# Column loads, tile-wise statistics and double-buffered rows around the first normalisation after the edge phase

**Profiler page.** One profiled execution on the slowest core, in us unless ns is written; L12 is line 12 of the kernel. 1 busy time (PEld: TensorE's weight loads), 2 busy tenths in 40 slices (PEclk: granted clock), 3 DMA queues, 4 the chain that ended last, 5 costly groups with the idle time before them and its releaser, 6 DMA issues.

```text
span 1604.5 us, 33379 instructions
## 1 busy us (share of the span) xinstructions
PE 1343.2 (84%) x5731; PEld 813.2 (51%) x5732; DVE 846.5 (53%) x2548; ACT 422.0 (26%) x1310; POOL 604.7 (38%) x651
## 2 busy tenths in 40 slices
PE   2778887788898799888986289894999789997998
PEld 1544554455565566556664156563444444445555
DVE  8567665665666566655662579625400330014755
ACT  2412222223233333333332122211100420014432
POOL 3267657777777677656566400000000000000000
PEclk7599999999999999999998699996999999999999
DMA  3434334444444444434345200001000000001000
GB/s 88 134 108 129 103 95 131 131 131 131 130 131 132 117 124 124 120 93 114 102 116 95 64 1 1 1 0 32 0 0 0 0 1 0 0 0 52 14 26 26
DMA packets 44123, 112.13 MB, mean 70 GB/s; under 512 B 11570, under 2 KB 24761, under 8 KB 44013
## 3 DMA queue, kind: packets, MB, share of 16 engines
q0 software_dynamic: 28224, 94.76, 21.9%
q1 hardware_dynamic: 15789, 16.15, 3.5%
HBM read 105.11 MB, written 5.76 MB: 69 GB/s over the span
## 4 chain that ended last, share of the span: by engine, by line
PE 45%; issue 30%; DVE 10%; DMA 4%; DVEq 4%; POOL 2%; ACTq 1%; ACT 1%; POOLq 0%; SPq 0%
PE bank L1572 15%; PE bank L1567 8%; DMA mid<-h_table,slots 4%; PE bank L1598 4%; PE bank L1844 3%; PE bank L1727 3%; DVEq L358 2%; DVE low L910 2%; DVE low L907 2%; PE bank L1717 2%; POOL mid L513 2%; PE bank L1825 1%; PE bank L1648 1%; PE bank L1879 1%; DVE stats L599 1%
## 5 line engine op out<-in xcount | busy, mean ns | idle before, releaser
L513 POOL DMA_INDIRECT mid<-h_table,slots x578 | 554.6, 960 | 279.5 <-ACT slots L1208 154.4
L1572 PE MATMUL bank<-mid,rows 128*100 x1424 | 439.8, 392 | 0.0
L818 DVE TENSOR_SCALAR mid<-rows,low 128x500 bf16<-128x500 uint16 x712 | 262.5, 369 | 262.3 <-PE bank L1567 172.5
L1567 PE MATMUL bank<-mid 128*128 128x500 bf16 x712 | 276.0, 388 | 96.6 <-SPq L409 48.9
L1572 PEld LDWEIGHTS bank<-mid,rows 128*100 128x100 f32 x1424 | 232.5, 172 | 97.0 <-issue 28.0
L1798 PE MATMUL bank<-adj,mid 125*128 (+1 forms) x1200 | 257.2, 376 | 10.4 <-DVE mid L990 9.8
L820 DVE SCALAR_TENSOR_TENSOR rows<-node_no,dst_of,low 128x100 f32 (+1 forms) x712 | 227.4, 319 | 21.2 <-PE bank L1572 6.7
L1208 ACT ACTIVATE slots<-src_of (+1 forms) x578 | 118.2, 205 | 324.4 <-PE bank L1572 246.7
L1798 PEld LDWEIGHTS bank<-adj,mid 125*128 (+1 forms) x1200 | 116.8, 97 | 150.3 <-DVE mid L990 10.1
L1567 PEld LDWEIGHTS bank<-mid 128*128 x712 | 70.3, 99 | 178.5 <-issue 147.9
L496 POOL TENSOR_TENSOR rstd<-veps,half 125x4 f32 (+1 forms) x20 | 20.2, 1010 | 323.4 <-DVE veps L607 323.4
(11 more groups left out here) (295 smaller groups left out, 1464.9 us busy)
## 6 DMA issues: line engine op xcount, KB each, us to landing
mid<-h_table,slots POOLq DMA_INDIRECT x578, 2.9
h_table<-adj SPq DMA_DIRECT2D x5, 560.0 KB
X<-in_x SPq DMA_DIRECT2D x5, 448.0 KB
out_dram<-X SPq DMA_DIRECT2D x5, 448.0 KB
mid<-in_L_ffn_w SPq DMA_DIRECT2D x2, 1024.0 KB
rows<-in_L_gnn_basis SPq DMA_DIRECT2D x1, 1024.0 KB
adj<-in_L_ffn_eW SPq DMA_DIRECT2D x1, 512.0 KB
adj<-in_L_ffn_eb SPq DMA_DIRECT2D x1, 500.0 KB
```

Of the source, the lines that this page charges most:

```text
L513: pool.indirect_dma_start(ring[:, u, :], None, h_table, bass.IndirectOffsetOnAxis(slots[:, u:u + 1], 0)).then_inc(gathered[u], 16)
L818: nc.vector.tensor_scalar(hot_key[:, base + u, :], key_win[:, deep, :], key_of[:, c], None, ALU.is_equal).then_inc(key_hot, 1)
L1567: mm(bank[deep][:, 0:KEYS], ring_bytes[:, bass.ds(at[u] + 4 * D, 2 * P)].bitcast(BF16), hot_key[:, base + u, :], start=new and u == 0, sto ...
L1572: mm(bank[3 + deep][0:BW, 0:D], hot_rel[:, base + u, :], ring_bytes[:, bass.ds(at[u], 4 * D)].bitcast(F32), start=new and u == 0, stop=Tru ...
```

**Starting point.**

| | before |
|---|---|
| median of runs | 1611.19 us |
| the profiled execution's own time | 1606.15 us |
| its span in the profile | 1604.5 us |
| PE, DVE, ACT, POOL busy | 84%, 53%, 26%, 38% of the span |
| gathers (L513) on POOL | 578, 554.6 us busy |
| chain that ended last | PE 45%, issue 30%, DVE 10%, DMA 4% |

**Task.**

```python
x = x + L0_gnn(layernorm(x), src, dst, edge_type)   # sum over edges of x[src] @ W[type], + x @ loop_weight + bias
xn = layernorm(x)                                   # per node: (x - mean) / sqrt(var + 1e-5)
weights = xn @ wr + br                              # one gate number per node
sel = the 1249 nodes of the largest weights
y = (gelu(xn[sel] @ w1 + b1) @ w2 + b2) * weights[sel]
x = x + xn + scatter(y, sel)
...                                                 # a GIN layer and a mixture of experts follow
```

**Change tried.** The 15 column loads are issued by SP, after the basis loads and ahead of the count of landed gathers, in place of POOL after the gathers. `add_sum` takes each tile's statistics in the edge phase. After the last tile DVE computes the five groups' variances at once, and POOL the five powers; the rows are normalised into two buffers, `nrm` and `nrm_odd`. PE transposes a group before it multiplies the group ahead of it by the gate's weights, with two sets of PSUM banks. `WB`, `wr_rep` and `rank_tri` lie elsewhere in SBUF, and two masks are made ahead of the gathers. The four engines' loops over the groups are unrolled.

```diff
 # SP, after the loads of basis and bias_row
+            col(b1_col[:, :], "L0_ffn_b1", p=P)      # sp.dma_start(...).then_inc(ld_small, 16)
...
+            sp.dma_start(br_col[:, :], a["L0_ffn_br"].partition_broadcast(P)).then_inc(ld_small, 16)
             sp.wait_ge(rng_ok, 1)
             laps = sp.value_load(rounds[0:1, 0:1], min_val=1, max_val=NGRP * PAD // RING)
 # POOL, after the gathers
-            col(b1_col[:, :], "L0_ffn_b1", p=P)      # pool.dma_start(...), 15 loads
...
-            with pool.Fori(0, G) as g:
-                ln_root(g, 1)
+            for g in range(G):
+                pool.wait_ge(ln_var, g + (G + 1))
+                ts = slice(g * TG, (g + 1) * TG)
+                pool.tensor_tensor(rstd[:, ts], veps1[:, ts], half[0:TP, 0:TG], ALU.pow).then_inc(ln_rstd, 1)
 # DVE, add_sum(t), in the edge phase
                 nc.vector.tensor_tensor(xt, xt, bank[7][0:TP, 0:D], ALU.add).then_inc(agg_read, 1)
+                dve.wait_ge(agg_read, t + 2)
+                nc.vector.bn_stats(stats[:, 0, :], xt).then_inc(st_ok, 1)
+                dve.wait_ge(st_ok, t + 1)
+                dve.wait_ge(mv_ok, t + 1)
+                nc.vector.bn_aggr(mv[:, 0, :], stats[:, 0, :]).then_inc(aggr_ok, 1)
+                dve.wait_ge(aggr_ok, t + 1)
+                nc.vector.tensor_copy(mv1[:, bass.ds(t, 1), :].rearrange("p a n -> p (a n)"), mv[:, 0, :]).then_inc(mv_ok, 1)
 # DVE, after the last tile
+            def normalise_rows(g):
+                rows_of = (nrm, nrm_odd)[g % 2]
+                if g == 0:
+                    dve.wait_ge(ln_rstd, 2 * G)
+                if g > 1:
+                    dve.wait_ge(ln_t, g + G)
+                    dve.wait_ge(dve_order, order.at(order.k - 1))
+                for j in range(TG):
+                    t = g * TG + j
+                    nc.vector.tensor_scalar(rows_of[:, j, :], X[:, t, :], means[:, t:t + 1], rstd[:, t:t + 1],
+                                            ALU.subtract, ALU.mult).then_inc(ln_nrm, 1)
...
+            for g in range(G):
+                ts = slice(g * TG, (g + 1) * TG)
+                nc.vector.tensor_scalar(veps1[:, ts], mv1[:, ts, 1], EPS, None, ALU.add).then_inc(ln_var, 1)
+            link(nc.vector.tensor_copy(means[:, :], mv1[:, :, 0]))
             dve.wait_ge(ld_small, 16 * 15)
-            ln_stats(0, 1)
-            with dve.Fori(0, G - 1) as g:
-                order.enter(g, LN_STEPS + 1)
-                ln_stats(g + 1, 1)
-                normalise_rows(g)
...
+            for g in range(G):
+                x_complete = normalise_rows(g)
 # PE (ACT's take_rows and take_gates go in the same order)
-            with pe.Fori(0, G) as g:
-                ln_transposes(g, 1, g * KD + KD * G)
...
+            turn_rows(0)
+            for g in range(1, G):
+                turn_rows(g)          # 8 transposes into bank[4 * (g % 2) + k]
+                gate_rows(g - 1)      # XT of the group before, times wr_rep, into bank[2]
+            gate_rows(G - 1)
```

More of the change, by code:

```diff
@@ L164, in gnn_ffn_kernel @@
         rstd = sb("rstd", [TP, NT])
+        mv1 = sb("mv1", [TP, NT, 2])
+        veps1 = sb("veps1", [TP, NT])
         br_col = sb("br_col", [P, 1])
@@ L227, in gnn_ffn_kernel @@
         nrm = low.anew(4100).take(TG * D, TP).rearrange("p (t d) -> p t d", t=TG)
+        nrm_odd = low.anew().take(TG * D, TP).rearrange("p (t d) -> p t d", t=TG)
         ring = mid.anew().take(RING * ROW).rearrange("p (u n) -> p u n", u=RING)
@@ L251, in gnn_ffn_kernel @@
         mid.anew()
-        WB = mid.take(N)
         w1 = mid.take(KD * H).rearrange("p (k n) -> p k n", k=KD)
         w2 = mid.take(HM * D).rearrange("p (k n) -> p k n", k=HM)
-        wr_rep = mid.take(KD * P).rearrange("p (k n) -> p k n", k=KD)
         b2_rows = mid.take(D, TP)
-        rank_tri = mid.take(TP, TP)
+        WB = mid.anew(RING * ROW).take(N)
         low.anew()
@@ L260, in gnn_ffn_kernel @@
         rank_tmp = [low.take(N // 4, TP, U8) for _ in range(2)]
+        wr_rep = low.take(KD * P).rearrange("p (k n) -> p k n", k=KD)
+        rank_tri = low.take(TP, TP)
         diag = hT[0:TP, 0:5, :].rearrange("p a n -> p (a n)")
@@ L330, in gnn_ffn_kernel @@
         xr_ok = sem("xr_ok")
+        st_ok, aggr_ok, mv_ok = sem("st_ok"), sem("aggr_ok"), sem("mv_ok")
         limits_ok, pads_ok = sem("limits_ok"), sem("pads_ok")
@@ L402, in _, with col @@
             sp.dma_start(bias_row, a["L0_gnn_bias_param"].unsqueeze(0)).then_inc(ld_w0, 16)
+            def col(dst, name, **kw):
+                sp.dma_start(dst, a[name].rearrange("(m p) -> p m", **kw)).then_inc(ld_small, 16)
+            col(b1_col[:, :], "L0_ffn_b1", p=P)
+            for i, name in enumerate(("L1_gnn_g0", "L1_gnn_b0", "L1_gnn_b1a", "L1_gnn_g1", "L1_gnn_bt1",
+                                      "L1_gnn_b2a", "L1_gnn_g2", "L1_gnn_bt2")):
+                col(gin_col[:, i, :], name, p=P)
+            col(sb1_col[:, :], "L1_ffn_sb1", p=P)
+            col(sb2_col[:, :], "L1_ffn_sb2", p=P)
+            sp.dma_start(eb1_col[:, :], a["L1_ffn_eb1"].rearrange("e p -> p e")).then_inc(ld_small, 16)
+            sp.dma_start(eb2_col[:, :], a["L1_ffn_eb2"].rearrange("(q e) p -> (e p) q", e=2)).then_inc(ld_small, 16)
+            sp.dma_start(wr_col[:, :], a["L0_ffn_wr"].rearrange("(k p) o -> p (k o)", p=P)).then_inc(ld_small, 16)
+            sp.dma_start(br_col[:, :], a["L0_ffn_br"].partition_broadcast(P)).then_inc(ld_small, 16)
             sp.wait_ge(rng_ok, 1)
@@ L504, in _ @@
                 ln_root(g, 0)
+            pool.memset(tri[:, :], 1.0).then_inc(consts, 1)
+            pool.memset(earlier[:, :], 1.0).then_inc(consts, 1)
+            pool.wait_ge(consts, 20)
+            pool.affine_select(out=tri[:, :], in_=tri[:, :], compare_op=ALU.is_gt, fill=0.0,
+                               base=0, pattern=[[-1, TP]], channel_multiplier=1).then_inc(consts, 1)
+            pool.affine_select(out=earlier[:, :].rearrange("p (t e j) -> p t e j", t=TG, e=NE),
+                               in_=earlier[:, :].rearrange("p (t e j) -> p t e j", t=TG, e=NE),
+                               compare_op=ALU.is_gt, fill=0.0, base=0,
+                               pattern=[[0, TG], [1, NE], [-1, NE]], channel_multiplier=0).then_inc(consts, 1)
             pool.wait_ge(rng_ok, 1)
@@ L514, in _ @@
                                             bass.IndirectOffsetOnAxis(slots[:, u:u + 1], 0)).then_inc(gathered[u], 16)
-            pool.memset(tri[:, :], 1.0).then_inc(consts, 1)
-            pool.memset(earlier[:, :], 1.0).then_inc(consts, 1)
-            pool.wait_ge(consts, 20)
-            pool.affine_select(out=tri[:, :], in_=tri[:, :], compare_op=ALU.is_gt, fill=0.0,
-                               base=0, pattern=[[-1, TP]], channel_multiplier=1).then_inc(consts, 1)
-            pool.affine_select(out=earlier[:, :].rearrange("p (t e j) -> p t e j", t=TG, e=NE),
-                               in_=earlier[:, :].rearrange("p (t e j) -> p t e j", t=TG, e=NE),
[L524 to L528, removed]
-            col(b1_col[:, :], "L0_ffn_b1", p=P)
[L530 to L538, removed]
             sent = pool.alloc_register("sent")
-            with pool.Fori(0, G) as g:
-                ln_root(g, 1)
+            for g in range(G):
+                pool.wait_ge(ln_var, g + (G + 1))
+                ts = slice(g * TG, (g + 1) * TG)
+                pool.tensor_tensor(rstd[:, ts], veps1[:, ts], half[0:TP, 0:TG], ALU.pow).then_inc(ln_rstd, 1)
             pool.wait_ge(a_ev, DEEP + NGRP)
@@ L830, in add_sum @@
                 nc.vector.tensor_tensor(xt, xt, bank[7][0:TP, 0:D], ALU.add).then_inc(agg_read, 1)
+                dve.wait_ge(agg_read, t + 2)
+                dve.sem_inc(dve_passed, 1)
+                nc.vector.bn_stats(stats[:, 0, :], xt).then_inc(st_ok, 1)
+                dve.wait_ge(st_ok, t + 1)
+                dve.wait_ge(mv_ok, t + 1)
+                dve.sem_inc(dve_passed, 1)
+                nc.vector.bn_aggr(mv[:, 0, :], stats[:, 0, :]).then_inc(aggr_ok, 1)
+                dve.wait_ge(aggr_ok, t + 1)
+                nc.vector.tensor_copy(mv1[:, bass.ds(t, 1), :].rearrange("p a n -> p (a n)"), mv[:, 0, :]).then_inc(mv_ok, 1)
             def hot_lane(at, tile, lane, deep, v):
@@ L861, in _ @@
             add_sum(NT - 1)
-            dve.wait_ge(agg_read, 1 + NT)
+            dve.wait_ge(mv_ok, 1 + NT)
+            def normalise_rows(g):
[9 more added lines that the diff above has]
+                                            ALU.subtract, ALU.mult).then_inc(ln_nrm, 1)
+                dve.wait_ge(ln_nrm, g * TG + (NT + TG))
+                xg = X[:, g * TG:(g + 1) * TG, :]
+                return order.step(nc.vector.tensor_tensor(xg, xg, rows_of, ALU.add))
+            for g in range(G):
+                ts = slice(g * TG, (g + 1) * TG)
+                nc.vector.tensor_scalar(veps1[:, ts], mv1[:, ts, 1], EPS, None, ALU.add).then_inc(ln_var, 1)
```

(49 more changed lines are left out.)

**Effect.** Change in run time: -0.88%.

| | before | after |
|---|---|---|
| median | 1610.27 us (1608.79 to 1613.02, 4 runs) | 1596.80 us (1594.56 to 1597.53, 4 runs) |
| the profiled execution's own time | 1606.15 us | 1597.53 us |
| its span | 1604.5 us | 1595.5 us |

The kernel after takes 0.9912 of the time before, with a 95% interval of 0.9894 to 0.9930: about 14 us less.

The account below looks back on a forecast made before the run. The prediction took one chain, from POOL's last gather through column loads and five groups in turn to the gate column, to set the time there. Its sum was 1611 - 25 + 5 = 1591 us, range 1580 to 1604.

Parts of the forecast that it names:

- The loads leave the chain, the gathers stay in it.: Behind the edge phase: column loads and statistics leave the chain; POOL still ends its gathers at about 879.6 us.
- Five powers on POOL, its long addition beside DVE's rows, the other rows, and a tail from the last rows to the gate column: 30.7 us from the last gather on.: Last gather to gate column: powers 5 x 1.04, group 0's rows ready about 890.3, four further groups 10.4, tail 9.6 us.
- The gate column about 25 us earlier, but for what the edge phase loses.: Behind the edge phase: the gate column starts at 910.3 instead of 935.47 us, 25 us earlier; edge-phase loss counted separately.
- the forecast's 910.3: Forecast start of the gate column in us, before the 5 us taken as lost in the edge phase.
- Statistics of about 1 us a tile, 20 us on DVE, of which 15 hide in DVE's slack.: Edge phase: 20 tiles' statistics on DVE, about 1 us each with waits; most of 20 us hides, 5 us lost.
- The 20 waits of PE for DVE: Edge phase before: PE waits for DVE's one-hots only 20 times, 39.5 us in all, so most statistics should hide.
- The loads at the start cost nothing.: Start of the kernel: the loads have some 25 us before their neighbours are needed; nothing taken for them.
- The strongest way to the other side: all 20 us of the statistics lost, and the loads holding up the first gathers by 10 us, which makes 1616.: Edge phase: statistics fall where PE waits for DVE, tiny column packets delay first gathers; 1616 us; slower overall had chance 0.07.

**Why the direction was right and the size was short.**

The main cause of the gain is that the 15 column loads left the chain behind the edge phase: moved alone they took the kernel from 1610.7 to 1595.6 us, and with the loads put back into the changed kernel it took 1608.7. The gain fell short of what the forecast had (1591 us for a measured 1597) because the tile-wise statistics cost about 10 to 12 us, not the 5 that were taken for them: added alone to the kernel before they made it 12 us longer, and the changed kernel with its statistics behind the last tile was 10 us shorter.

- *The loads leave the chain, the gathers stay in it.* Right. Before, POOL issued the loads behind its last gather, and DVE stood idle for 25.93 us until the last had landed. After, POOL goes from its last gather (889.32) straight to the five powers (889.33). On "DMA: Bandwidth & Descriptors" in the section "SWDGE vs HWDGE vs iDMA" the Trainium skill has it that loads issued by SP get their descriptors from hardware, with a faster setup than GpSimd's software. The traces of before and after agree: but for the first two these loads took SP 0.43 to 0.69 us each to issue, and POOL mostly 0.74.
- *Five powers on POOL, its long addition beside DVE's rows, the other rows, and a tail from the last rows to the gate column: 30.7 us from the last gather on.* Right to a tenth: 889.32 to 919.99 is 30.7 us, where it took 55.9 before. Its pieces were right to 0.3 us, and two such errors cancel: the powers took 5.0 us for 5.2, the tail 9.9 for 9.6. The place where POOL's addition collides with DVE's rows was foreseen too: four row operations took 5.50 us beside it and 1.38 alone. The Trainium skill, "SBUF — State Buffer", section "Who interferes with whom", says that GpSimd and a VectorE operation in a mode with two ports take a shared pair of ports whole, and that whichever is second waits for the other's whole instruction. The trace agrees: the addition held from 894.28 for 4.36 us, and the rows that started at 894.33 took 4.1 us longer. That the rows run in such a mode no run here shows.
- *The gate column about 25 us earlier, but for what the edge phase loses.* Right for the stretch behind the last gather, which became 25.2 us shorter. The last gather itself ended 9.7 us later (889.32 for 879.60) where 5 us were taken, and that is the whole miss at the gate column: 919.99 us, where the forecast's 910.3 and its 5 us make 915.3. The change without its statistics in the edge phase took 1586.8 us, 24 us less than the kernel before beside it.
- *Statistics of about 1 us a tile, 20 us on DVE, of which 15 hide in DVE's slack.* This is the step that failed, as a size. The 1 us was estimated from the 1.22 us of the long addition and the 1.38 us of the rows of four tiles, which are other operations. In the trace of the kernel after, the statistics' three operations and the waits between them put off DVE's next one-hot from 0.7 to 2.2 us behind the start of each tile's addition (`add_sum`), 1.5 us more, so some 27 us in the 18 tiles that have a next one-hot. Of these, 10 to 12 us stayed visible, some two fifths instead of a quarter. The 20 waits of PE for DVE were read as rare, but DVE's work per tile is also done 20 times, just ahead of a group's first one-hot; PE's waits for DVE rose to 33. A share of busy time (DVE 53%) says that slack exists, not that it lies there.
- *The loads at the start cost nothing.* Right for the edge phase: with the loads alone moved, the tiles' additions start 3.0 to 3.5 us later than before (one of them 0.7), and the delay does not grow from tile 1 to tile 20. The 3 us themselves lie ahead of tile 1, and of these 1.5 ahead of the loads (last section).
- *The strongest way to the other side: all 20 us of the statistics lost, and the loads holding up the first gathers by 10 us, which makes 1616.* Neither came in full: 10 to 12 us of the statistics were lost, and with the loads alone moved the last gather ended 3.2 us later.

What the rest of the change brings (two buffers, the transposes a group ahead, the powers together, the masks made earlier) is seen by difference: with the loads early, 1595.6 to 1586.8 us, so 9 us. In the traces of these two kernels, the stretch from the last gather to the gate column is 36.2 and 30.4 us. In the whole change the statistics in the edge phase use that up, which is why the whole change (1596.8) and the loads alone (1595.6) come out alike. The statistics also need not have moved there: after the last tile DVE waits 11.96 us for POOL anyway, and taken at that place all 20 tiles' statistics ended in time.

By what way the statistics cost 10 to 12 us is shown in part only. The table divides the time from tile 1's addition to tile 20's in PE's busy and idle time (us, worked out from the traces, one execution each, the same 2260 matmuls):

| kernel | tile 1 to 20 | PE busy | of it at half clock | PE idle | waits for DVE's one-hots | waits for landed gathers |
|---|---|---|---|---|---|---|
| before | 572.6 | 494.7 | 31.6 | 77.8 | 33.9 | 40.1 |
| loads alone moved | 572.5 | 493.5 | 27.9 | 79.0 | 29.3 | 45.9 |
| change, statistics behind the last tile | 575.8 | 497.7 | 37.0 | 78.1 | 25.5 | 47.3 |
| whole change | 581.0 | 498.9 | 33.4 | 82.1 | 41.8 | 36.0 |
| change, loads back on POOL | 586.9 | 509.8 | 56.6 | 77.1 | 42.0 | 30.7 |
| statistics alone added | 583.8 | 505.8 | 48.0 | 78.0 | 44.2 | 27.2 |

In the three kernels with statistics in the edge phase PE waits 8 to 10 us longer for DVE, but 4 to 13 us less for the gathers. So its idle time grew by 4.3 us in the whole change and hardly at all in the other two. There PE's busy time grew, by 15.1 and 11.1 us, with 25.0 and 16.4 us more of it at half clock (1.2 instead of 2.4 GHz); half of that, 12.5 and 8.2 us, is an estimate of what the clock cost. In the five runs with the statistics alone the mean granted clock was 0.928 to 0.936, in the fourteen of the kernel before 0.933 to 0.939. The waits at the one-hots are thus not the whole account, and in two of three traces not the larger part of it. In all three 5.7 to 5.8 us of the loss arise at one place: from tile 9 to tile 12 the kernels with the statistics took 91.1 to 91.2 us, at a clock of 0.94, and the others 85.4 to 86.9 us at 0.96 to 0.98. Why PE stands more at half clock with the statistics stays open, and one execution alone can lie off by some us: the change without them lost 3.2 us from tile 1 to tile 20 as well.

**What to carry to other kernels.**

Take off the chain what waits for nothing: loads of constants belong at the start, on a queue that has time, and that one move was worth the whole result here. Before work is moved into another stage's slack, look at the spot and not at the share of busy time: what does the engine do next, and who is waiting for it? And measure what it costs there by adding it alone, because the price need not show where it is looked for: here waits for one engine grew, waits for another shrank, and PE's time at half clock changed too. And look first for slack at the place that the work already stands in; here it had become free by the first move.

**What was not expected of the hardware.**

- All three kernels with the loads on SP reach the edge phase's first visits 1.5 to 1.7 us late (98.6 to 98.9 us instead of 97.1), and the others do not (97.1 and 97.3). The delay arises at 7 us, where DVE's conversion of `src` took 2.5 to 2.7 us instead of 0.9 to 1.3; SP issues the moved loads only from about 54 us on. Beside this conversion POOL clears two small tiles, and these clearings took 0.10 and 0.13 us where the conversion was long, and 0.45 and 0.46 us where it was short, so that each time one of the two engines was the slower. Why it fell out so in just these three kernels is not known.
- Behind the gate column nothing was changed but the places of three tiles in SBUF. From there to the end the six profiled executions took between 669.0 and 675.5 us (before 669.0, after 675.5), and not by whether the loads were moved: with the statistics alone added it was 675.3, with the loads alone moved 675.0. In the executions of before and after, one group of 160 matmuls had a mean of 406 and 434 ns, and in the latter PE's granted clock fell to half within that stretch once more. Differences of some 6 us in one pair of traces are thus not put down to the change.
